# The group norm's root by Newton steps on VectorE, and four pieces of work at other places in a three-stage pipeline

## The edit

The power on GpSimd and the widening on ScalarE are replaced by three Newton steps and a widening copy on VectorE, right after the variance has left PSUM. On TensorE, receptance goes behind the first projection of the next group's keys, one replication of v goes ahead, the gate projection goes behind the transpose of the MLP's input, and the first state sum stands between the second and the third MLP block. In the fill the queue waits for the stacks' transfers, then issues x, two weights and the row maxima, and only then the other weights; VectorE's setup work is reordered.

```diff
-        power = sb("power", [P, TT * NH1])
+        power = sb("power", [P, TT])
...
             stacks(0)
+            sp.wait_ge(k_in, 96)
             load_x(0)
-            load_h(1)
             for dst, name in L0_LATER:
                 sp.dma_start(dst[:], io[name]).then_inc(l0_w, 16)
+            place_max(0)
+            load_h(1)
             for dst, k, m in w1_parts:
...
             for dst, name in L1_LOADS:
                 sp.dma_start(dst[:], io[name]).then_inc(l1_w, 16)
-            place_max(0)
...
                 if first(g):
                     pe.wait_ge(qkv_lo_done, i + 1)
-                pe.wait_ge(hlo_done, g + 1)
+                if i == 0:
+                    pe.wait_ge(hlo_done, g + 1)
...
                 if a: scores_T(6, g0); scores_T(7, g0)
+                if b: v_rep(3, g1)
                 if ahead: q_proj(g0 + 1)
+                if a: attend(1, g0)
+                if b: v_rep(4, g1)
+                if ahead: k_proj(0, g0 + 1)
                 if c: ffn_recept(g2)
-                if a: attend(1, g0)
-                if b: v_rep(3, g1)
-                if ahead: k_proj(0, g0 + 1)
-                if b: v_rep(4, g1)
                 if ahead: k_proj(1, g0 + 1)
                 if b: v_rep(5, g1)
                 if a: out_proj(g0)
                 if c: ffn_value(g2)
-                if b: v_rep(6, g1); gate_proj(g1); v_rep(7, g1)
+                if b: v_rep(6, g1); v_rep(7, g1)
                 if a: turn_norm(g0)
+                if b: gate_proj(g1)
+                if a: mlp_up(0, g0); mlp_up(1, g0)
                 if b: y_sum(0, g1)
-                if a: mlp_up(0, g0); mlp_up(1, g0); mlp_up(2, g0); mlp_up(3, g0)
+                if a: mlp_up(2, g0); mlp_up(3, g0)
...
-            def widen(g):
-                act.wait_ge(gpow_done, g + 1)
-                fn(g_wide.rearrange("p t (n s) -> p (t n) s", s=S),
-                   g_rstd[:, :].unsqueeze(2).broadcast_to([P, TT * NH1, S]), ACT.Copy).then_inc(gwide_done, 1)
...
-                if ahead: h_high(g0 + 1)
+                if ahead and not first(g0): h_high(g0 + 1)
                 if a: max_T(g0)
+                if a and first(g0): h_high(g0 + 1)
...
+                if a: pick(1, g0)
+                if ahead: k_high(0, g0 + 1)
                 if c: recept_tanh(g2)
-                if a: pick(1, g0)
-                if ahead: k_high(0, g0 + 1); k_high(1, g0 + 1)
+                if ahead: k_high(1, g0 + 1)
...
-            def group_power(g):
-                taken(pool, "var", g)
-                tt(g_rstd[:, :], gv[:, :], power[:, :], ALU.pow).then_inc(gpow_done, 1)
...
                     for t in range(4, S): read_state(t, g1)
-                    group_power(g1)
                 if a: ln_power(0, g0)
...
+            def widen(g):
+                taken(dve, "var", g)
+                ts(g_rstd[:, :].bitcast(i32), gv[:, :].bitcast(i32), -0.5, float(0x5f3759df), mult,
+                   add).then_inc(newton_done, 1)
+                for n in range(3):
+                    k = g * 10 + 3 * n
+                    dve.wait_ge(newton_done, k + 1)
+                    tt(g_t[:, :], g_rstd[:, :], g_rstd[:, :], mult).then_inc(newton_done, 1)
+                    dve.wait_ge(newton_done, k + 2)
+                    stt(g_t[:, :], g_t[:, :], -0.5, gv[:, :], mult, mult).then_inc(newton_done, 1)
+                    dve.wait_ge(newton_done, k + 3)
+                    stt(g_rstd[:, :], g_t[:, :], 1.5, g_rstd[:, :], add, mult).then_inc(newton_done, 1)
+                dve.wait_ge(newton_done, g * 10 + 10)
+                nc.vector.tensor_copy(g_wide.rearrange("p t (n s) -> p (t n) s", s=S),
+                                      g_rstd[:, :].unsqueeze(2).broadcast_to([P, TT * NH1, S])
+                                      ).then_inc(gwide_done, 1)
...
-                if ahead: k_low(0, g0 + 1); k_low(1, g0 + 1)
+                if ahead: k_low(0, g0 + 1)
                 if a: residual("out", res, x_ob[:, :, :], xob_done, g0)
+                if ahead: k_low(1, g0 + 1)
...
-                if b: var_out(g1)
+                if b: var_out(g1); widen(g1)
...
             nc.vector.memset(w_sh[:, :, :, 0], 0.0).then_inc(setup, 1)
-            nc.vector.memset(k_stack[0:DH, :, :].bitcast(f32), 0.0).then_inc(setup, 1)
...
+            nc.vector.memset(power[:, :], -0.5).then_inc(setup, 1)
+            qkv_low(0)
+            nc.vector.memset(k_stack[0:DH, :, :].bitcast(f32), 0.0).then_inc(setup, 1)
+            dve.wait_ge(small_w, 16 * len(SMALL))
+            ts(gn_half[:, :, :], cols[:, GNW:GNB + 1, :], 0.5, None, mult).then_inc(setup, 1)
+            ts(q_bias[:, :], cols[:, QB, :], 1.0 / DH, None, mult).then_inc(setup, 1)
+            qkv_low(1)
             dve.wait_ge(mask_in, 16)
             dve.wait_ge(mask_done, 1)
             ts(mask[:, 0:L], mask_i[:, :], 0, MASKED, ALU.is_equal, mult).then_inc(setup, 1)
...
+            qkv_low(2)
             dve.wait_ge(setup, SETUP)
```

More of the change, by code:

```diff
@@ L170, in build @@
         sq = ruk
-        gv, g_rstd = (sb(n, [P, TT * NH1]) for n in ("gv", "g_rstd"))
+        gv, g_rstd, g_t = (sb(n, [P, TT * NH1]) for n in ("gv", "g_rstd", "g_t"))
         z = sb("z", [P, H, T])
@@ L244, in build @@
         s0_done, state_done, rs_done = sem("s0_done"), sem("state_done"), sem("rs_done")
-        sq_done, gpow_done, gwide_done = sem("sq_done"), sem("gpow_done"), sem("gwide_done")
+        sq_done, newton_done, gwide_done = sem("sq_done"), sem("newton_done"), sem("gwide_done")
         z2_done, z_done = sem("z2_done"), sem("z_done")
@@ L947, in both @@
                 if a: exp_table()
-                if b: widen(g1)
             for dst, name in SMALL:
@@ L992, in rms_power @@
                 pool.wait_ge(ssm_done, g + 1)
-                tt(rms[:, :], ssm[:, :], power[:, 0:TT], ALU.pow).then_inc(rms_done, 1)
+                tt(rms[:, :], ssm[:, :], power[:, :], ALU.pow).then_inc(rms_done, 1)
             def h_low(g):
@@ L1001, in ln_power @@
                 pool.wait_ge(vare_done[i], g + 1)
-                tt(rstd[:, i, :], vare[:, i, :], power[:, 0:TT], ALU.pow).then_inc(rstd_done[i], 1)
-            def group_power(g):
-                taken(pool, "var", g)
-                tt(g_rstd[:, :], gv[:, :], power[:, :], ALU.pow).then_inc(gpow_done, 1)
+                tt(rstd[:, i, :], vare[:, i, :], power[:, :], ALU.pow).then_inc(rstd_done[i], 1)
             def first_states(g):
@@ L1318, in both, with qkv_low @@
                 if ahead: v_out(1, g0 + 1)
+            def qkv_low(i):
+                dve.wait_ge(qkv_hi_done, i + 1)
+                stt(qkv_lo[:, i, :, :].rearrange("p h c -> p (h c)"), qkv_w[i], 1.0 if i else 1.0 / DH,
+                    qkv_hi[:, i, :, :].rearrange("p h c -> p (h c)").bitcast(f32), mult, sub).then_inc(qkv_lo_done, 1)
             nc.vector.memset(w_sh[:, :, :, 0], 0.0).then_inc(setup, 1)
-            nc.vector.memset(k_stack[0:DH, :, :].bitcast(f32), 0.0).then_inc(setup, 1)
             nc.vector.memset(zero_row[:, :].bitcast(f32), 0.0).then_inc(setup, 1)
```

## The computation

```python
# layer 0
q = (latents @ q_w + q_b); kv = (h @ kv_w + kv_b)        # h = [context, x]
attn = where(mask, einsum('bkhd,bnhd->bhkn', q, kmat) / DH, -inf)
attn_out = einsum('bhkn,bnhd->bkhd', softmax(attn), v) @ out_w + out_b + residual
out = gelu(rmsnorm(attn_out) @ mlp_w1 + mlp_b1) @ mlp_w2 + mlp_b2 + residual
# layer 1
xa = _ln(x, ln1_w, ln1_b); sx = shifted(xa) - xa
...                       # token mixing gives xw, xk, xv, xr, xg
w = exp(-exp(time_decay + tanh(xw @ decay_w1) @ decay_w2))
r, k, v = xr @ Wr.T, xk @ Wk.T, xv @ Wv.T; g = silu(xg @ Wg.T)
def step(s, inp):
    a = k_l[..., :, None] * v_l[..., None, :]
    out = einsum('bhs,bhst->bht', r_l, faaaa * a + s)
    return a + w_l[..., None] * s, out
gm = mean(y); gv = mean((y - gm) ** 2)                     # over the 8 channels of a head
y = ((y - gm) * rsqrt(gv + 1e-5)) * gn_w + gn_b
x = x + y * g @ Wo.T
xc = _ln(x, ln2_w, ln2_b); ...                             # xk2, xr2 by the same shift
x = x + sigmoid(xr2 @ fWr.T) * (square(relu(xk2 @ fWk.T)) @ fWv.T)
```

## Where the time went without the edit

| what | value |
|---|---|
| time, median of 3 runs | 819.65 us (810.49 to 819.97) |
| profiled execution, time / span | 814.3 us / 812.5 us |
| TensorE matmul busy | 624.0 us (77%) |
| VectorE busy | 457.4 us (56%), 759 instructions |
| ScalarE busy | 258.5 us (32%) |
| GpSimd busy | 310.9 us (38%), 190 instructions |
| mean granted TensorE clock | 0.84 of full speed |
| chain that ended last | PE 51%, DVE 17%, issue 13%, POOL 9% (the power at L1006: 7%) |

### Its profile

The page is one execution under the profiler, slowest core; times in us unless marked ns, Lnnn a source line. Parts: engine busy times, 40 slices in busy tenths (PEclk is TensorE's granted clock), DMA queues, the critical chain, the costliest instruction groups (busy, mean ns, idle before and its releaser), DMA issues.

```text
span 812.5 us, 10768 instructions
## 1 busy us (share of the span) xinstructions
PE 624.0 (77%) x3992; PEld 484.9 (60%) x3992; DVE 457.4 (56%) x759; ACT 258.5 (32%) x512; POOL 310.9 (38%) x190
## 2 busy tenths in 40 slices
PE   3147878797988799879979798879987995667524
PEld 2146856485676667667668567666766674545213
DVE  5125266826783468626874588445873767258412
ACT  3015314322444225322542244412542162223001
POOL 4020024443633453452634354254445243534350
PEclk9658879897999679895999799977998898979556
DMA  3995700920084004900093008500390000000000
GB/s 108 123 339 47 87 1 27 98 34 1 28 79 67 0 24 36 110 1 2 26 94 50 0 27 68 75 0 2 32 112 2 1 2 1 13 1 0 14 0 13
DMA packets 43765, 35.47 MB, mean 44 GB/s; under 512 B 28112, under 2 KB 33936, under 8 KB 43600
## 3 DMA queue, kind: packets, MB, share of 16 engines
q1 hardware_dynamic: 43152, 34.58, 31.0%
q10 hardware_dynamic: 576, 0.42, 0.2%
HBM read 13.71 MB, written 2.11 MB: 19 GB/s over the span
## 4 chain that ended last, share of the span: by engine, by line
PE 51%; DVE 17%; issue 13%; POOL 9%; SPq 4%; ACT 3%; DMA 2%; DVEq 0%; POOLq 0%; ACTq 0%
PE bank L527 7%; POOL g_rstd L1006 7%; PE bank L393 5%; PE bank L412 4%; PE bank L538 4%; PE bank L501 4%; PE bank L488 4%; SPq L359 3%; PE bank L621 2%; PE bank L471 2%; DVE kv L1226 2%; PE bank L440 2%; DVE kv L1222 2%; PE bank L421 2%; PE bank L403 2%
## 5 line engine op out<-in xcount | busy, mean ns | idle before, releaser
L1033 POOL TENSOR_TENSOR kv<-r,kv 128x512 f32<-128x512 f32 x64 | 90.5, 1419 | 73.8 <-DVE kv L1226 73.8
L1006 POOL TENSOR_TENSOR g_rstd<-gv,power 128x64 f32<-128x64 f32 x8 | 84.4, 10553 | 74.3 <-DVE gv L1236 74.3
L1226 DVE TENSOR_TENSOR_SCAN kv<-w_sh,kv 128x512 f32<-128x512 f32 x64 | 95.0, 1484 | 2.2
L1018 POOL TENSOR_TENSOR kv<-kv,xa 128x512 f32<-128x512 f32 x32 | 37.2, 1176 | 119.2 <-DVE kv L1191 118.7
L471 PE MATMUL bank<-k_stack,q_stack 128*128 128x128 f32 x256 | 49.7, 366 | 19.3 <-issue 17.3
L471 PEld LDWEIGHTS bank<-k_stack,q_stack 128*128 128x128 f32 x256 | 47.2, 280 | 24.1 <-issue 22.0
L538 PE MATMUL bank<-w,prob_T 128*128 128x256 f32 x256 | 60.2, 384 | 0.0
L538 PEld LDWEIGHTS bank<-w,prob_T 128*128 128x128 f32 x256 | 47.5, 190 | 14.7 <-issue 9.2
L1086 DVE TENSOR_REDUCE nmax<-bank 128x4 f32<-128x512 f32 x64 | 41.3, 683 | 21.0 <-PE bank L471 18.9
L1222 DVE TENSOR_TENSOR kv<-k,bank 128x504 f32<-128x504 f32 x64 | 42.6, 666 | 11.0 <-PE bank L613 11.0
L421 PE MATMUL bank<-ident,xh 128*128 128x128 f32 x64 | 14.2, 360 | 43.7 <-DVE xh L1164 43.7
(11 more groups left out here) (193 smaller groups left out, 1458.0 us busy)
## 6 DMA issues: line engine op xcount, KB each, us to landing
k_stack<-k_hi SPq DMA_DIRECT2D x32, 256.0 KB, 11.0
h_T<-in_h_T SPq DMA_DIRECT2D x8, 512.0 KB, 3.4
q_stack<-n_hi SPq DMA_DIRECT2D x32, 128.0 KB, 5.1
k_stack<-k_lo SPq DMA_DIRECT2D x16, 256.0 KB, 13.4
q_stack<-n_lo SPq DMA_DIRECT2D x16, 128.0 KB, 7.5
x_tok<-in_x SPq DMA_DIRECT2D x8, 256.0 KB, 3.4
out<-o SPq DMA_DIRECT2D x8, 256.0 KB, 2.2
w<-in_w SPq DMA_DIRECT2D x1, 1024.0 KB, 18.6
```

What stands on the lines that cost most here:

```text
L1006: tt(g_rstd[:, :], gv[:, :], power[:, :], ALU.pow).then_inc(gpow_done, 1)
L1033: tt(states, r1[:, :, :, :].rearrange("p h b l -> p (h b) l"), states, mult).then_inc(rs_done, 1)
L1226: nc.vector.tensor_tensor_scan(states, w_sh[:, :, :, :].rearrange("p h b l -> p (h b l)"), states, 0.0, mult, add).then_inc(state_done, 1)
```

## On the chip

The edit saved 11.7% of the run time.

The kernel with the change takes 721.57 us (median of 4 runs, 720.06 to 722.9) beside 818.96 us before (4 runs, 810.49 to 819.97): a ratio of 0.883, 95% interval 0.8768 to 0.8892. Every ratio here compares only the runs within 1.5% of the fastest of their own kernel. The profiled execution has a span of 720.3 us beside 812.5 us, 92.2 us less, and a mean granted TensorE clock of 0.884 beside 0.840.

What follows compares the result with a forecast made beforehand. TensorE was taken to set the time in steady groups but idle at every group boundary. Savings of 46 + 10 + 5 = 61 us took 819.65 to 759 us, raised to 764 for new VectorE waits, range 744 to 788.

Steps and rivals of the forecast that it cites:

- the sum of 61 us: Whole kernel: 46 us at boundaries, 10 from gate and state sums, 5 net in the fill, from 819.65 to 759 us.
- 46 us at the boundaries: Group boundaries: about 5 us back at each of seven, about 8 in the last group; 46 of 55.3 us of waits.
- 10 at gate and state sums: TensorE's waits before state sums (19.5 us) and gate projection (10.7): 10 of 30.2 us gained, the rest moves to other waits.
- 5 in the fill: Fill: earlier row maxima give 6 of 10.1 us, first projection 2 of 13.1; late weights at first MLP leave 5 net.
- The deduction of 5 us: Whole kernel: some gain returns as new waits on VectorE, 2 to 3 us longer per group, so 764 instead of 759 us.
- strongest way to a slower kernel: VectorE ends last, ten operations delay later work 3 us or more per group, weights late: near 835 us; slower by over 2%: 0.02.
- an earlier first projection: Fill: the first projection starts earlier, saving some 2 of 13.1 us of wait.

## Afterwards

### Why the prediction was right in its direction and wrong in its size

The forecast was 764 us (744 to 788); the kernel takes 721.57 us. The direction and the waits that would go were right, but the sum of 61 us had nothing for faster matmuls.

**The main cause, as measured.** The power -0.5 of 128x64 variances held GpSimd for 10.55 us at the end of each of eight rounds, and the small power of the next layer norm stood behind it. TensorE was idle for about 5.2 us at each boundary, its granted clock fell there from 2.4 to 1.2 GHz, and it stayed low for the next 7 to 19 us, with TensorE busy nearly throughout. Three Newton steps and the widening on VectorE take 3.0 us and in the full rounds are over before anyone waits. With the root changed alone the kernel took 740.95 us beside 808.87 us (ratio 0.9185, about 66 of the 95 us that the whole ratio of 0.883 is worth there).

**The failed step: matmul time was held constant.** The prediction counted the waits that would go (46 us at the boundaries, 10 at gate and state sums, 5 in the fill) and put the change of TensorE's own time at nothing, without a reason. The waits came about as counted. From the variance to the transpose of x1, six rounds gave 74.33 - 42.02 = 32.3 us, and the last round and drain 111.24 - 101.83 = 9.4 us: 41.7 for the 46 (with the root changed alone 32.3 + 12.3 = 44.6). The fill gave 5.5 for the 5. But from the transpose to the row maxima, where no instruction was removed, six rounds gave another 94.93 - 72.19 = 22.7 us. TensorE's busy time went from 624.0 to 591.0 us for the same 3,992 matmuls. The rows needed to see this were in the trace before: 5.1 us without a matmul, then stretches at a granted clock of 0.50 with TensorE 100% busy, in every full round. Between the two traces the change gives 92.2 us where the sum had 61: 22.7 more in that stretch, 12.3 more before the next variance (22.3 for 10, below) and 0.5 more in the fill, less 4.3 of the 46.

**That it is the clock, and that idle time lowers it.** In the kernel before, with 22 matmuls put into each hole and the power left where it was, the stretch from the variance to the transpose stayed 12.3 us long, and the one behind it, 13.3 to 18.0 us long before, took 10.7 to 10.8 us in five of six rounds. The time was 795.45 us beside 808.87 (ratio 0.985, interval 0.9793 to 0.9907). Work was added and time saved. In the third round the stretch behind the filled hole still took 19.05 us; the last section says what stands there.

The Trainium skill ("TensorE: Matmul & The Clock Gate", Part 1, What's actually happening) says that TensorE's clock has two levels, 1.2 GHz by default and 2.4 GHz released by activity. The traces agree on both levels and on what idle time does: 0.50 and 1.00 of full speed inside the stretches. By that rule the low clock should go with the hole, and it did in five of six rounds. Being busy was not enough at once, though: behind the hole TensorE ran 15.3 us at 0.50 while busy in 15.29 of them.

**Gate, state sums and receptance: 10 us forecast, 22.3 measured in that stretch.** The prediction took a third of the 30.2 us of waits before the gate projection and the state sums. Idle time in the stretch from the row maxima to the variance fell by 43.65 - 31.49 = 12.2 us over six rounds (each stretch less its busy time), near the forecast: the two waits fell from 30.2 to 3.0 us, while the wait at the transpose of the MLP's input rose from 6.2 to 20.1 us. The busy time there fell by another 10.1 us (312.80 to 302.68), which was again missing from the sum; with the root alone it had already fallen by 5.9 us, to 306.94. The clock was low behind these holes as well. Before, TensorE's wait of 2.8 us ahead of the state sums was followed by this (first line the stretch with the wait, then what came next; the columns are length, busy time of PE, PEld, DVE, ACT and POOL, granted clock, DMA share, GB/s):

```profile
507.00:512.40 5.40, 2.56 (x18) 2.22 (x18) 4.05 (x6) 3.48 (x6) 2.72 (x3) 1.00 1.09 114
512.40:516.50 4.10, 4.03 (x20) 2.62 (x21) 4.03 (x4) 0.04 (x1) 1.28 (x1) 0.58 1.05 112
516.50:521.00 4.50, 4.50 (x42) 4.36 (x44) 0.69 (x2) 2.52 (x6) 1.65 (x1) 1.00 0.45 121
```

With these orders alone the kernel took 788.23 us beside 808.87 (ratio 0.9764, about 19 us), and the stretch fell by 19.9 us. In that trace they cost 4.2 us in the last rounds. That the clock, and not only the wait, paid here is argued from the traces: no run filled these holes.

**The deduction of 5 us was wrong.** The prediction went from 759 to 764 us for new waits on VectorE, and its strongest way to a slower kernel had VectorE end last. VectorE is busy 67% of the span, and the ten operations sit in a gap in which it had waited for TensorE: at the boundary shown, of 3.33 us before, 0.29 us of wait are left. There they displace nothing.

**The fill.** Forecast 5, measured 5.5 to the first variance, and 6.1 us with the fill changed alone. The placing of the row maxima stood behind the other weights in the queue's program order: TensorE waited 10.1 us for it, and 2.5 us once it stood ahead of them. The other term, 2 us for an earlier first projection, did not reach the scores: with the fill alone the projection starts 3.3 us earlier, but the scores behind it only 0.65 us. Whether the fill alone shortens the whole time is open: the medians of all runs are 806.33 and 808.87 us, with single runs spread over 20 us.

### What to carry to other kernels

When idle time on TensorE goes, look at the granted clock behind the hole before you price it: here each us of idle time at a boundary (32.3 in six rounds) brought another 0.7 us (22.7) of faster matmuls behind it, and 0.9 us (28.7) with the root changed alone. Cheap matmuls in a hole that can't be closed are worth trying: they gave 1.5% here (0.9 to 2.1%). And a small operation on a slow path matters by what queues behind it on its engine: the power's own result was not needed first in the full rounds, but the layer norm's power behind it was. Putting the small power ahead of the large one was not run.

### What the runs showed of the hardware that had not been expected

- The low clock lasts. After 5.1 us of idle time TensorE stayed at 0.50 for over 15 us while busy 100% of the time, in three of the six rounds before, and for 7 to 8 us in the others (the stretch from the transpose to the row maxima took 13.3 to 13.5 us beside 17.8 to 18.9). What decides between the two was not found; with the same instructions the kernel with only the fill changed took 11.44 us in one of these places. It may be why the kernel before spreads over 801.21 to 821.1 us and the kernel after over 720.06 to 722.9; that is argued, not shown.
- The third round has a stall of its own, in all six traces: VectorE stands idle for 1.9 to 2.4 us before it reads out the same row maxima, with no releaser in the profile, and a transfer on the instruction queue (q14) starts within 0.5 us of that idle time's start. After the change (the transfer starts at 327.19):

```profile
326.09 0.69 DVE L1076 TENSOR_TENSOR v_tok<-bank,rows 128x512 f32<-128x512 f32 x1
329.12 1.29 DVE L1081 TENSOR_REDUCE nmax<-bank 128x4 f32<-128x512 f32 x2 [2.35 <-issue]
```

```profile
319.70:326.73 7.03, 7.03 (x49) 6.62 (x48) 6.13 (x23) 0.28 (x2) 0.69 (x1) 1.00 0.00 0
326.73:330.00 3.27, 2.03 (x19) 1.89 (x19) 0.92 (x3) 1.02 (x2) 0.00 (x0) 1.00 0.02 5
330.00:334.00 4.00, 2.86 (x12) 2.09 (x12) 3.87 (x8) 1.09 (x2) 0.00 (x0) 0.67 0.00 2
334.00:338.00 4.00, 4.00 (x13) 2.32 (x12) 1.89 (x3) 1.68 (x4) 0.00 (x0) 0.50 0.00 0
```

  TensorE waited 1.24 us and 1.14 us for VectorE in the two pieces before the 0.50, and the stretch from the transpose to the row maxima took 18.67 us beside 10.6 to 10.8 in the other five. With the root changed alone the same stall is there (2.39 us of VectorE, 1.28 and 1.14 us of TensorE), but the clock did not fall and the stretch took 12.73 us. So the stall costs about 2 us, and the low clock that follows it in the other trace about 6 more. That the stall is the loading of instructions is argued from the queue's name and the coincidence; no run moved it, and why the clock fell in one trace and not in the other stays open.
- The power on GpSimd took 10.55 us for 128x64 and 0.70 us for 128x2, 15 times the time for 32 times the row (only these two shapes were seen). The ten VectorE operations of the same 128x64 cost 0.20 to 0.23 us each, 0.26 us from start to start with each waiting for the last.
